# A recommendation tower: in the last turn, the second half's gathered rows are transposed right behind the first half's, into other PSUM banks

**Profile.** How to read it: one execution, slowest core, us unless ns; L and a number is a source line. 1 busy time by engine, 2 the same in 40 slices (tenths; PEclk the granted TensorE clock), 3 DMA queues, 4 the chain that set the end, 5 groups by cost and what they waited for, 6 DMA issues and landing times.

```text
span 365.3 us, 14622 instructions
## 1 busy us (share of the span) xinstructions
PE 325.9 (89%) x6292; PEld 312.0 (85%) x6292; DVE 266.4 (73%) x550; ACT 144.8 (40%) x297; POOL 252.1 (69%) x263
## 2 busy tenths in 40 slices
PE   0479587799999999999999999999999999999677
PEld 0469486799989998899989998899889998999566
DVE  4699789575876778787868778677769688673642
ACT  2328723332525233443326253432326152522632
POOL 6777777775377777777777777777777777777000
PEclk9998879899999999999999999999999999999999
DMA  7996962243123232243223232243224132222000
GB/s 168 262 247 171 298 197 61 54 138 76 47 71 101 87 110 66 56 136 105 67 57 135 53 108 68 55 136 108 65 57 137 50 108 72 50 51 50 14 0 1
DMA packets 14782, 35.55 MB, mean 97 GB/s; under 512 B 5464, under 2 KB 6616, under 8 KB 14768
## 3 DMA queue, kind: packets, MB, share of 16 engines
q0 software_dynamic: 8192, 16.79, 17.7%
q1 hardware_dynamic: 6576, 18.57, 17.4%
HBM read 35.34 MB, written 0.01 MB: 97 GB/s over the span
## 4 chain that ended last, share of the span: by engine, by line
PE 80%; DMA 5%; DVE 5%; issue 5%; ACT 3%; SPq 2%; DVEq 0%; ACTq 0%
PE ps L592 40%; PE ps L641 13%; PE ps L599 6%; PE ps L626 6%; PE ps L600 6%; PE ps L604 6%; DVE onehot L462 3%; DMA cold_rows<-tbl_dram 3%; DMA gram_or_hidden<-tbl_dram 2%; PE ps L666 1%; SPq L205 1%; ACT x_cols L340 1%; DVE hot_lo L431 1%; PE ps L716 1%; ACT hot_hi L335 1%
## 5 line engine op out<-in xcount | busy, mean ns | idle before, releaser
L265 POOL DMA_INDIRECT cold_rows<-tbl_dram,index x256 | 251.2, 981 | 85.9 <-issue 75.6
L592 PE MATMUL ps<-onehot,hot_hi 125*128 125x256 f32 x640 | 167.2, 297 | 22.4 <-DVE hot_lo L431 14.0
L462 DVE TENSOR_SCALAR onehot<-hot_index,row_number 125x512 fp32r<-125x512 int32 x320 | 166.8, 521 | 20.6 <-DMA hot_index<-hot_ids_dram 3.6
L592 PE MATMUL ps<-onehot,hot_lo 125*128 125x256 f32 x640 | 162.6, 290 | 0.0
L592 PEld LDWEIGHTS ps<-onehot,hot_hi 125*128 125x128 f32 x640 | 127.6, 199 | 25.5 <-issue 18.5
L592 PEld LDWEIGHTS ps<-onehot,hot_lo 125*128 125x128 f32 x640 | 127.8, 200 | 0.0
L331 ACT ACTIVATE x_cols<-ps 128x512 f32<-128x512 f32 x40 | 49.4, 1234 | 42.4 <-PE ps L592 42.4
L641 PE MATMUL ps<-x_cols 128*26 128x26 f32 x4096 | 51.7, 192 | 12.0 <-issue 5.1
L641 PEld LDWEIGHTS ps<-x_cols 128*26 128x26 f32 x4096 | 43.4, 103 | 21.5 <-issue 19.1
L340 ACT ACTIVATE x_cols<-ps 128x512 f32<-128x512 f32 x34 | 39.4, 1263 | 39.6 <-PE ps L626 39.6
L471 DVE COPY x_cols<-ps 128x512 f32<-128x512 f32 x30 | 33.9, 1222 | 8.7 <-PE ps L626 8.7
(11 more groups left out here) (61 smaller groups left out, 263.7 us busy)
## 6 DMA issues: line engine op xcount, KB each, us to landing
hot_index<-hot_ids_dram SPq DMA_DIRECT2D x7, 768.0 KB, 4.5
cold_rows<-tbl_dram,index POOLq DMA_INDIRECT x256
hot_index<-hot_ids_dram SPq DMA_DIRECT2D x7, 512.0 KB
pairs_or_weighed<-tbl_dram SPq DMA_DIRECT2D x3, 448.0 KB
gram_or_hidden<-tbl_dram SPq DMA_DIRECT2D x3, 448.0 KB
hot_index<-hot_ids_dram SPq DMA_DIRECT2D x5, 256.0 KB, 9.9
dense_rows<-dense_dram SPq DMA_DIRECT2D x8, 128.0 KB
cold_rows<-tbl_dram SPq DMA_DIRECT2D x2, 448.0 KB
```

The costliest lines, as they stand in the source:

```text
L265: pool.indirect_dma_start(cold_rows[:, h, slot, :], None, tables[COLD[slot]], bass.IndirectOffsetOnAxis(ap=index[:, i, at:at + 1], axis=0) ...
L462: done = dve.tensor_scalar(onehot[:, g % RING, e].rearrange("p t b -> p (t b)"), both, row_number[0:HOT_ROWS, c:c + 1], None, ALU.is_equal)
L592: done = pe.matmul(o, part[:, 2 * a + t, c, :], onehot[:, g % RING, e, t, :], start=c == 0 and part is hot_hi, stop=c == HOT_CHUNKS - 1 an ...
```

**Old kernel.**

| what | value |
|---|---|
| median of three executions | 367.86 us (365.4 to 368.48) |
| the profiled execution | 367.09 us, span 365.3 us |
| TensorE busy | 325.9 us, 89% of the span |
| VectorE, ScalarE, GpSimd busy | 266.4, 144.8, 252.1 us |
| cold transposes (L626), 256 in all | 31.0 us busy, so 1.94 us for sixteen |
| mean granted TensorE clock | 0.981 of full speed |

**Computes.**

```python
e = jnp.stack([tbl_f[ids[:, f]] for f in range(26)], axis=1)   # 2048 x 26 x 128
combined = concatenate([dense[:, None, :], e], axis=1)         # 27 rows per sample
inter = einsum('bfd,bgd->bfg', combined, combined)[:, iu0, iu1]  # 351 pairs
z = concatenate([dense, inter, dense], axis=1)                 # 607
h = maximum(z @ W_top1 + b_top1, 0)                            # 512
h = maximum(h @ W_top2 + b_top2, 0)                            # 256
y = h @ W_top3
```

**Patch.** In the last turn alone, the second half's sixteen transposes move from behind the first half's dots to ahead of them, into banks 0, 1, 6 and 7, which had held the hot rows, once those are stored. VectorE's two stores of the second half move ahead of its split of the dense rows and its turn of the first dots; ScalarE's order stays. In the other turns the transposes stand where they stood, now inside the block that is skipped in the last turn, and a new block, taken only in the last turn, stands ahead of the first dots.

```diff
+LAST_COLD_PS = [COLD_PS[0], [0, 1, 6, 7]]
...
-        def cold_bank(m):
+        def cold_bank(m, last):
             h, b = divmod(m, N_COLD)
-            return COLD_PS[h][b]
+            return (LAST_COLD_PS if last else COLD_PS)[h][b]
...
 # ScalarE
-                store_cold(i, N_COLD, N_COLD + 2)
+                store_cold(i, N_COLD, N_COLD + 2, last=last)
...
 # VectorE
                 if not first:
-                    store_cold(i, 0)
+                    store_cold(i, 0, last)
+                if last:
+                    store_cold(i, 1, last)
                 onehots(4)
...
                 onehots(7)
-                store_cold(i, 1)
+                if not last:
+                    store_cold(i, 1, last)
                 onehots(8, 9)
...
 # TensorE
-            def turn_cold(i, h):
+            def turn_cold(i, h, last=False):
+                if last:
+
+                    pe.wait_ge(hot_stored, SUPERS * COUPLES)
                 for b in range(N_COLD):
-                    bank = cold_bank(h * N_COLD + b)
+                    bank = cold_bank(h * N_COLD + b, last)
...
             def rows_and_dots(i):
                 with pe.If(i < SUPERS - 1):
                     read_hot(i + 1, False, 0, 1)
+                with pe.If(i > SUPERS - 2):
+                    turn_cold(i, 1, True)
                 multiply_rows(i, 0)
                 with pe.If(i < SUPERS - 1):
                     read_hot(i + 1, False, 2)
-                turn_cold(i, 1)
-                with pe.If(i < SUPERS - 1):
+                    turn_cold(i, 1)
                     read_hot(i + 1, False, 3, 4)
                 multiply_rows(i, 1)
```

More of the change, by code:

```diff
@@ L268, in _, with cold_store @@
                             ).then_inc(gathered[h][b], 16)
-        def cold_bank(m):
+        def cold_bank(m, last):
             h, b = divmod(m, N_COLD)
-            return COLD_PS[h][b]
-        def cold_store(m):
+            return (LAST_COLD_PS if last else COLD_PS)[h][b]
+        def cold_store(m, last):
             h, b = divmod(m, N_COLD)
             slots = COLD_BANKS[b]
-            src = ps[:, cold_bank(m), 0:len(slots) * 128].rearrange("d (r b) -> d r b", b=128)
+            src = ps[:, cold_bank(m, last), 0:len(slots) * 128].rearrange("d (r b) -> d r b", b=128)
             return x[:, h * HALF:(h + 1) * HALF, 1 + slots[0]:2 + slots[-1]].rearrange("d b r -> d r b"), src
@@ L335, in split_table, with store_cold @@
                 act.activation(hot_hi[:, t].rearrange("p c d -> p (c d)"), staged[t], ACT.Copy).then_inc(hi_ready, 1)
-            def store_cold(i, *banks):
+            def store_cold(i, *banks, last=False):
                 for m in banks:
                     act.wait_ge(cold_turned, i * COLD_TURNS + m + 1)
-                    act.activation(*cold_store(m), ACT.Copy).then_inc(cold_stored[m % 2], 1)
+                    act.activation(*cold_store(m, last), ACT.Copy).then_inc(cold_stored[m % 2], 1)
             def place_dense(i):
@@ L466, in make_onehot, with store_cold @@
                     done.then_inc(onehot_ready, 1)
-            def store_cold(i, h):
+            def store_cold(i, h, last):
                 for m in range(h * N_COLD + 1, (h + 1) * N_COLD, 2):
                     dve.wait_ge(cold_turned, i * COLD_TURNS + m + 1)
-                    dve.tensor_copy(*cold_store(m)).then_inc(cold_stored[m % 2], 1)
+                    dve.tensor_copy(*cold_store(m, last)).then_inc(cold_stored[m % 2], 1)
             def supertile(i, first, last):
```

**Outcome.** Faster: a run takes 0.65% less time than it did.

The kernel takes 365.09 us (median of 15 executions, 362.22 to 365.69) against 366.92 us of the kernel before beside it (15, 363.69 to 368.62). The ratio is 0.9935, with a 95% interval from 0.9907 to 0.9962: 2.4 us faster, between 1.4 and 3.4.

A forecast was written before the change was run, and what follows sets the result against it. The last turn's end was taken to be bound by a chain of hand-overs, with VectorE's stores releasing the second dots. 367.86 - 3.0 (shorter wait) + 0.3 (jumps) = 365.2 us, range 363.7 to 366.8.

The forecast's parts named there:

- The wait: Last turn, between both halves' dots: VectorE's two stores release the second dots; moved ahead, 348.0 becomes 345.0, minus 3.0 us.
- The room for the sixteen transposes: Last turn, ahead of the first dots: 1.94 us of transposes fit TensorE's waiting gap, delaying those dots at most 0.2 us.
- The tail: Last turn, behind the start of the second dots: unchanged by the change.
- The term for the jumps: Other seven turns: one jump each over the untaken block, counted as 0.3 us in all, up to 0.8.
- The way to the slower side: Other seven turns: each jump stalls TensorE 0.6 us, costing 4.2, time 369.1 us; slower by over 1% had chance 0.04.

The follow-up runs named there:

- the kernel with two blocks: The changed kernel with its new block cut into two, each skipped separately in the other seven turns: 0.9934 times the kernel before, median 364.21 us.

**Why the prediction was right.**

**The main cause.** In the last turn the dots of the second half (TensorE's products of each sample's rows with each other) waited for VectorE: after the first half's dots it turned them (1.05 us), copied pairs (about 0.9 us) and only then made its two stores of the second half's rows (2.17 us). The change puts the second half's transposes and stores ahead, where they run while TensorE waits for the first stores and multiplies the first rows; the second dots then wait for the turn alone. From the first transposes to the second dots it is 7.20 us instead of 10.30, and the last turn is 25.15 us instead of 28.26 (25.18 in another kernel with the new order, 28.28 and 28.27 in two others with the old one). That is 3.1 us, where 3.0 was forecast, and within the interval of the whole gain (2.4 us, 1.4 to 3.4).

**The wait was read rightly, and it takes both halves of the change.** The prediction had VectorE's two stores, not ScalarE's, release the second dots, and had these start at 345.0 us of the trace before instead of 348.0; they start at 344.9, counted from the first transposes. With TensorE's transposes moved alone, VectorE's order left, the second dots still waited for VectorE's stores, 10.47 us after the first transposes, and the kernel was slower, 1.0034 times (1.0002 to 1.0066) the time before. With VectorE's stores put ahead of its copies alone, TensorE's order left, the last turn became 0.77 us shorter. The other 2.3 us of the 3.1 came only with the rows transposed before the first dots are done, so that VectorE's stores can precede its turn.

**The room for the sixteen transposes was there.** The prediction had the first dots at most 0.2 us later; they start 3.71 us after the first transposes, against 3.68 before. TensorE's work now fills just the gap in which it waited for the first stores.

**The tail was unchanged, as the prediction said.** From the second dots to the last copy of the result it is 15.25 us after and 15.26 before.

**The term for the jumps was mis-sized.** The prediction took 0.3 us, up to 0.8, for the block that the other seven turns jump over, from a 0.12 us gap at such a jump. No cost was found: the kernel before with such a block added took 0.9999 times its time (0.9966 to 1.0031), and with the block cut into four 0.9976 times (0.9949 to 1.0003). The interval of the first leaves room for 1.1 us, 0.16 us a turn; that of the second, with four times the jumps, for 0.1 us in all.

The 0.15 us by which the changed kernel's turns are longer in its trace looks like such a price, but isn't one that these runs bear out: among eight traces the mean turn runs from 40.40 to 40.63 us, 40.40 to 40.46 without the block, 40.46 to 40.58 with one, 40.63 with two, 40.47 with four. In the changed kernel's trace the added time is not at the jump: the first dots follow the lookups ahead of them as soon as before. Of the 0.93 us by which its six turns are longer, 0.88 can be found in the pair products, which take 5.23 to 5.29 us in four of them and 5.04 in the rest, as in all six before. In three of the long ones TensorE waits 0.17 to 0.19 us for VectorE's `pairs_lo`. But a kernel without the block has such a turn too (5.27 us, one of six), and the kernel with two blocks, whose mean turn is the longest, has only two, so what moves the turns stays open. The change also folds two branches of those turns into one, and no run did that alone. The way to the slower side that the prediction named, a stall of 0.6 us at each jump, did not come about.

**That the time came so close is partly luck.** 365.2 us was forecast and 365.09 measured. But the sum began at 367.86 us, the median of three executions, where fifteen give 366.92; from there it would have ended at 364.2. By the difference it is 2.7 us forecast and 2.4 (1.4 to 3.4) measured.

**What stays open** is the 0.7 us between the 3.1 us of the last turn and the 2.4 us of the time. It lies inside the interval, and the runs can't tell a small loss in the other turns from none. The kernel with VectorE's stores alone put ahead of its copies misses in the other direction: 0.77 us less in the last turn of its trace, 1.9 us (0.8 to 3.1) by time.

**What to carry to other kernels.**

Where an in-order engine stands between two steps of another, moving the producer forward can gain nothing until the consumer's place in that engine's queue moves too: here, with TensorE's half of this change alone the kernel lost 0.3%, with both it gained 0.65%. Read which store, not which transpose, ends the wait, and ask what the gap held: with its sixteen transposes gone from a gap of 4.3 us, TensorE's clock fell to half. A turn that differs was better kept in the loop body behind a branch here (25.15 us, no cost found for the jumps) than written out behind the loop (31.90 us).

**What was not expected of the hardware.**

**A gap without work halved TensorE's clock.** With TensorE's sixteen transposes moved ahead and VectorE's order left, the gap between the first and the second dots stayed 4.3 us long and held no work of TensorE; the granted clock was 0.77 of full speed in the gap and 0.50 (1.2 GHz) in the 3.3 us behind it, and 256 dots took 3.20 us instead of 2.33. In the kernel before, the same gap between the dots holds the sixteen transposes and then 2.0 us of waiting, and the clock stays at 1.00. The Trainium skill, in "TensorE: Matmul & The Clock Gate", Part 1, has it that "the default state is throttled, and activity releases the throttle"; this trace agrees. One long gap is not the only way there: with the last turn written out behind the loop the clock fell to 0.50 too, within the 72 dots that followed stops of 1.96 and 1.25 us with 56 dots between them.

**TensorE stopped in code written out behind the loop.** With TensorE's last turn written out there, it stood still for 1.96, 1.01 and 2.30 us amid its dots, the second and the third time 128 dots after the stop before. Four instruction packets (0.07 MB) went through the DMA queues in the 22 us around, where the kernel before has none, and the last turn took 31.90 us instead of 25.15. That this code was loaded while it ran, and used up faster than it came, is the likely cause, and is not shown by a run of its own. In the changed kernel one such packet moves at 357.7 us, under products that start 0.12 us apart, and TensorE doesn't stop; the dots, 256 in 2.33 us, start 0.009 us apart. The Trainium skill, in "Runtime: NRT & Kernel Launch", section on instruction fetch mechanics, calls the fetch hidden by the pace of issue as long as the code runs in sequence. If the reading above is right, it was not hidden here, and the measurement decides.
